# Loads of the first head issued among the last stores of the projection, and the last stores split over two queues

## The edit

`load_head` can now load a range of groups (four batches each) and Q or K alone. SyncE's loop over pairs of batches ends three pairs earlier; behind the stores of each of the batches 10 to 13 it issues a quarter of the first half of head 0 (batches 0 to 7), after a wait that these batches have been stored. The stores of the last batch are divided anew: SyncE takes five, and ScalarE takes four, the values among them. Behind them the two queues load only the groups of batches 8 to 15. Head 0 then comes in 16 loads instead of 8, and the waits on `head_in` count so.

```diff
@@ -78,19 +78,22 @@
                      scr["e"][:, bass.ds(h, 1), :, at:at + EW].rearrange("l o d y -> (o d) l y")).then_inc(done, 16)
 
 
-def load_head(eng, scr, keep, h, hp, parts=(0, 1)):
+def load_head(eng, scr, keep, h, hp, parts=(0, 1), groups=(0, G), keys=(False, True)):
 
     def inc(dst, src):
         eng.dma_start(dst, src).then_inc(keep["head_in"][hp], 16)
 
-    one, half = bass.ds(h, 1), BG * DH
+    gs, bs = slice(*groups), slice(groups[0] * BG, groups[1] * BG)
+    of_q, of_k, half = bass.ds(h, 1), bass.ds(h + H, 1), BG * DH
     for hl in parts:
-        inc(keep["q_shift"][hp][:, hl], scr["qk"][hl, one].rearrange("o b d (r s) -> (o d r) b s", r=R))
-        inc(keep["q_rep"][hp][half * hl:half * hl + half],
-            scr["qk"][hl, one].rearrange("o (g b) d i -> (o b d) g i", g=G))
-        for twice in (0, 1):
-            inc(keep["k_rep"][hp][half * twice:half * twice + half, hl],
-                scr["qk"][hl, bass.ds(h + H, 1)].rearrange("o (g b) d i -> (o b d) g i", g=G))
+        if False in keys:
+            inc(keep["q_shift"][hp][:, hl, bs], scr["qk"][hl, of_q, bs].rearrange("o b d (r s) -> (o d r) b s", r=R))
+            inc(keep["q_rep"][hp][half * hl:half * hl + half, gs],
+                scr["qk"][hl, of_q, bs].rearrange("o (g b) d i -> (o b d) g i", b=BG))
+        if True in keys:
+            for twice in (0, 1):
+                inc(keep["k_rep"][hp][half * twice:half * twice + half, hl, gs],
+                    scr["qk"][hl, of_k, bs].rearrange("o (g b) d i -> (o b d) g i", b=BG))
 
 
 def project(nc, io, scr, keep, sb, pb, sem):
@@ -188,6 +191,7 @@
             .then_inc(out_done[par], 16)
 
     by_scalar = ((0, 2), (0, 3))
+    by_scalar_last = ((0, 2), (0, 3), (0, 1))
 
     def high_of(par, m):
 
@@ -207,13 +211,15 @@
     with nc.Block() as block:
         @block.sync
         def _(sp):
-            def store_qk(b, par):
+            def store_qk(b, par, last_one=False):
                 one = bass.ds(b, 1)
                 for m in range(2 * KD):
                     sp.wait_ge(qklo_ready, 2 * KD * b + m + 1)
                     for hl in (0, 1):
-                        if (hl, m) not in by_scalar:
+                        if (hl, m) not in (by_scalar_last if last_one else by_scalar):
                             store_rows(sp, b, par, hl, m)
+                if last_one:
+                    return
                 sp.wait_ge(v_stored, 2 * b + 2)
                 sp.dma_start(scr["v"][one].rearrange("o (t p) d -> p (o t) d", p=P), v_sb[:, par])\
                     .then_inc(out_done[par], 16)
@@ -243,14 +249,21 @@
                 load_positions(sp, scr, keep["e_shift"][hp], hp, keep["e_in"][hp])
             sp.wait_ge(rows_ready, 1)
             sp.dma_start(scr["rows"], rows[:, :, :]).then_inc(misc_done, 16)
-            with sp.Fori(0, B // 2) as bb:
+            with sp.Fori(0, B // 2 - 3) as bb:
                 for par in (0, 1):
                     store_qk(bb * 2 + par, par)
+            for par in (0, 1):
+                sp.wait_ge(out_done[par], 16 * OUTS * (1 + G * BG // 4))
+            for b, (hl, keys) in zip(range(B - 6, B - 2), ((0, False), (0, True), (1, False), (1, True))):
+                store_qk(b, b % 2)
+                load_head(sp, scr, keep, 0, 0, parts=(hl, ), groups=(0, G // 2), keys=(keys, ))
+            store_qk(B - 2, 0)
+            store_qk(last, 1, last_one=True)
 
             sp.wait_ge(misc_done, 16)
             for par in (0, 1):
                 sp.wait_ge(out_done[par], 16 * OUTS * (B // 2 + 1))
-            load_head(sp, scr, keep, 0, 0, parts=(0, ))
+            load_head(sp, scr, keep, 0, 0, parts=(0, ), groups=(G // 2, G))
 
         @block.scalar
         def _(act):
@@ -275,7 +288,7 @@
                                                  scale=mods[:, KD * CA + k, bass.ds(b, 1)])
                 last_.then_inc(h_ready, 1)
 
-            def qkv_out(i, par):
+            def qkv_out(i, par, last_one=False):
                 b = 2 * i + par
                 act.wait_ge(out_done[par], (i + 1) * 16 * OUTS)
                 for m in range(2 * KD):
@@ -292,8 +305,14 @@
                     nc.scalar.copy(v_sb[:, par, 2 * j:2 * j + 2], v_ps[:, j]).then_inc(v_stored, 1)
                     if j == 0:
                         act.wait_ge(qkhi_ready, 2 * KD * (b + 1))
-                        for hl, m in by_scalar:
+                        for hl, m in by_scalar_last if last_one else by_scalar:
+                            if m < KD:
+                                act.wait_ge(qklo_ready, 2 * KD * b + m + 1)
                             store_rows(act, b, par, hl, m)
+                if last_one:
+                    act.wait_ge(v_stored, 2 * b + 2)
+                    act.dma_start(scr["v"][bass.ds(b, 1)].rearrange("o (t p) d -> p (o t) d", p=P), v_sb[:, par])\
+                        .then_inc(out_done[par], 16)
 
             act.wait_ge(pos_in, 32)
             nc.scalar.mul(wpos_hi[:, :, :], wpos[:, :, :], WS).then_inc(whi_ready, 1)
@@ -330,10 +349,10 @@
             qkv_out(B // 2 - 2, 1)
             norm_out(last, 1)
             qkv_out(B // 2 - 1, 0)
-            qkv_out(B // 2 - 1, 1)
+            qkv_out(B // 2 - 1, 1, last_one=True)
             for par in (0, 1):
                 act.wait_ge(out_done[par], 16 * OUTS * (B // 2 + 1))
-            load_head(act, scr, keep, 0, 0, parts=(1, ))
+            load_head(act, scr, keep, 0, 0, parts=(1, ), groups=(G // 2, G))
 
         @block.gpsimd
         def _(pool):
@@ -687,7 +706,7 @@
 
             with pool.Fori(0, H // 2) as hh:
                 for hp in (0, 1):
-                    pool.wait_ge(head_in[hp], 16 * LOADS * (hh + 1))
+                    pool.wait_ge(head_in[hp], 16 * LOADS * (hh + 2 - hp))
                     alone(pool, passage_pool)
                     with pool.Fori(0, S // (2 * QS)) as k:
                         for slot in (0, 1):
@@ -818,7 +837,7 @@
             pe.wait_ge(fill_ready, FILLS)
             for hh in range(H // 2):
                 for hp in (0, 1):
-                    pe.wait_ge(head_in[hp], 16 * LOADS * (hh + 1))
+                    pe.wait_ge(head_in[hp], 16 * LOADS * (hh + 2 - hp))
                     pe.wait_ge(e_in[hp], 16 * R * (hh + 1))
                     alone(pe, passage_pe)
                     for cp in range(NCH):
```

## The program it belongs to

```python
h = _layernorm(x) * (1 + ca) + sa
Q, K, V = (split_heads(h @ W + b) for W, b in ((Wq, bq), (Wk, bk), (Wv, bv)))
E = (rel_sinusoidal_enc(T, D) @ Wpos + bpos).reshape(2 * T - 1, H, dh)
att = softmax((Q @ K.T + rel_to_abs(Q @ E.T)) / sqrt(dh))
x = x + ga * (merge_heads(att @ V) @ Wo + bo)
h = _layernorm(x) * (1 + cb) + sb
x = x + gb * ffn(h)          # router takes 4 of 16 blocks per row
```

## Baseline

| what | value |
|---|---|
| time, median of 3 runs (lowest to highest) | 2193.43 us (2193.17 to 2195.12) |
| the profiled execution, its own time | 2193.11 us |
| its span | 2191.3 us |
| TensorE matmul busy | 2093.7 us, 96% of the span |
| VectorE busy | 1712.2 us, 78% |
| ScalarE busy | 1109.0 us, 51% |
| GpSimd busy | 1028.2 us, 47% |

### Profiler output for the unedited kernel

How to read it: one execution, slowest core, us unless ns; L and a number is a source line. 1 busy time by engine, 2 the same in 40 slices (tenths; PEclk the granted TensorE clock), 3 DMA queues, 4 the chain that set the end, 5 groups by cost and what they waited for, 6 DMA issues and landing times. The chain is left out here.

```text
span 2191.3 us, 95992 instructions
## 1 busy us (share of the span) xinstructions
PE 2093.7 (96%) x41952; PEld 1003.6 (46%) x41968; DVE 1712.2 (78%) x2219; ACT 1109.0 (51%) x2095; POOL 1028.2 (47%) x1339
## 2 busy tenths in 40 slices
PE   7995999999999999999999999999997499999998
PEld 4562333333333333333333333333333266666665
DVE  5774888888888888888888888888885577777775
ACT  3563555555555555555555555555553244444444
POOL 2332666666666666666666666666662000000000
PEclk9997999999999999999999999999999699999999
DMA  5778121232322323123221232212100422222320
GB/s 156 233 238 175 23 51 24 47 48 39 53 24 48 47 38 54 24 48 47 39 53 24 48 48 41 51 24 48 24 14 15 144 68 82 82 82 78 84 86 32
DMA packets 313227, 141.48 MB, mean 65 GB/s; under 512 B 213764, under 2 KB 298372, under 8 KB 312756
## 3 DMA queue, kind: packets, MB, share of 16 engines
q1 hardware_dynamic: 294676, 118.47, 26.3%
q10 hardware_dynamic: 18208, 17.68, 2.7%
HBM read 91.44 MB, written 44.66 MB: 62 GB/s over the span
## 5 line engine op out<-in xcount | busy, mean ns | idle before, releaser
L780 PE MATMUL s_ps<-e_shift,stat_e 128*32 128x512 f16 x12288 | 848.8, 382 | 3.0 <-POOL stat_e L684 3.0
L746 DVE TENSOR_REDUCE neg_max<-s_ps 128x2 f32<-128x1024 f32 x512 | 627.1, 1225 | 246.7 <-PE s_ps L796 246.2
L680 POOL TENSOR_TENSOR stat_k<-q_rep,mask_b 128x128 f16<-128x128 f16 x1024 | 479.0, 499 | 512.4 <-PE s_ps L796 506.6
L712 ACT ACTIVATE probs<-s_ps,shift 128x512 f32<-128x512 f32 x1024 | 647.5, 683 | 48.6 <-ACT shift L708 1.5
L752 DVE STREAM_TRANSPOSE pt<-probs 128x1024 f32<-128x1024 f32 x513 | 633.2, 1234 | 0.0
L684 POOL TENSOR_TENSOR stat_e<-q_shift,mask_r 128x1024 f16<-128x1024 f16 x256 | 484.8, 1894 | 0.0
L780 PEld LDWEIGHTS s_ps<-e_shift,stat_e 128*32 128x32 f16 x12288 | 281.4, 96 | 438.5 <-issue 201.0
L812 PE MATMUL o_ps<-pt,vq 32*32 32x256 f32 x16992 | 393.9, 388 | 26.1 <-DVE pt L741 22.4
L708 ACT ACTIVATE shift<-neg_max 128x2 f32<-128x2 f32 x512 | 104.2, 204 | 617.0 <-DVE neg_max L746 617.0
L780 PE MATMUL s_ps<-k_rep,stat_k 128*32 128x512 f16 x4096 | 398.4, 379 | 0.0
L1049 POOL TENSOR_TENSOR rstd<-vare,half 128x4 f32<-128x4 f32 x16 | 16.1, 1006 | 427.9 <-DVE vare L1091 427.9
(11 more groups left out here) (156 smaller groups left out, 1853.2 us busy)
## 6 DMA issues: line engine op xcount, KB each, us to landing
k_rep<-qk_scratch SPq DMA_DIRECT2D x62, 256.0 KB, 5.2
qk_scratch<-qk SPq DMA_DIRECT2D x96, 128.0 KB
x_in<-in_x SPq DMA_DIRECT2D x19, 512.0 KB, 6.0
o_scratch<-o_acc SPq DMA_DIRECT2D x68, 128.0 KB, 3.6
v_scratch<-v_sb SPq DMA_DIRECT2D x16, 512.0 KB
vq<-v_scratch SPq DMA_DIRECT2D x64, 128.0 KB, 4.4
inv<-inv_scratch SPq DMA_DIRECT2D x32, 256.0 KB
pv<-o_scratch SPq DMA_DIRECT2D x32, 256.0 KB
```

Of the source, the lines that this page charges most:

```text
L680: last_ = nc.gpsimd.tensor_tensor(stat_k[:, slot, u], q, m, ALU.mult)
L712: nc.scalar.activation(probs[:, pp, u * T:(u + 1) * T], s_ps[:, pp, u], ACT.Exp, bias=shift[:, pp, u:u + 1], scale=SOFT).then_inc(exp_done, 1)
L746: nc.vector.tensor_reduce(neg_max[:, pp], s_ps[:, pp], AX.X, ALU.max, negate=True)\
L780: last_ = nc.tensor.matmul(s_ps[32 * g:32 * g + 32, half, u], stat(g), moving(g), start=start, stop=stop, skip_group_check=True)
```

## A guess before measuring

One chain of transfers, not TensorE, was taken to bound the kernel where the change acts. 2193.4 - 7 (earlier scores) + 1.5 (projection) gave about 2188.0 us, likely between 2185.3 and 2191.5.

## Measured

The edit hardly moved the run time (-0.25%).

| | before | changed |
|---|---|---|
| time, median (lowest to highest; 14 runs each) | 2195.05 us (2192.9 to 2203.39) | 2189.72 us (2186.6 to 2196.23) |
| ratio to the kernel before, 95% interval | | 0.9975 (0.9965 to 0.9984) |
| span of the profiled execution | 2191.3 us | 2186.7 us |

The change makes the kernel 0.25% faster, about 5.5 us. The 14 runs of before include those measured beside the changed kernel, which is why their median is not that of the first table.

The account below looks back on a forecast made before the run.

Parts of the forecast that it names:

- GpSimd's staging: Before the first scores: loads land near 196, so its 3.8 us end at about 200, under the fills; scores near 201.4.
- The issue of the loads at the end: ScalarE's half of head 0's loads: half as much left, so issue shrinks from 3.9 us to about 2.
- The last store would land 2 to 2.5 us earlier: Last batch's stores: with one row store and the values off SyncE, the last lands near 188.4.
- The projection would lose 1.5 us to the added loads: Batches 10 to 13: eight added 128 KB loads leave little slack in ScalarE's buffer waits; 1.5 us charged.
- The strongest way to the other side: Last four batches: q_shift's small pieces delay stores, ScalarE waits some 2.5 us in each; 10 us lost, 2196.4 us.
- the saving ahead of the scores: From the last batch's stores to attention's first scores: scores begin near 201.4 instead of 208.54, 7 us gained.

## Afterwards

### Why the prediction was right in its total, with three terms mis-sized

The forecast was 2188.0 us from 2193.4, 0.25% faster; measured was a ratio of 0.9975 (0.9965 to 0.9984). The main cause of the gain is the early loads: with them alone the stretch from the first copy of the last batch's values to the first scores fell from 27.83 to 23.21 us and the kernel took 0.9983 of the time (0.9973 to 0.9993). With the divided stores alone it fell only to 27.07 us, and the time did not move (0.9999, 0.9987 to 1.001). What the stores add to the early loads is seen in the trace alone, 0.65 us.

- *GpSimd's staging (building `stat_k` and `stat_e` out of the loaded Q) would slip under the fills of the buffers, and the scores would follow TensorE's matmuls on filled-in dummy values*: right. Before, GpSimd began 13.9 us after the loads started and TensorE waited 3.03 us for `stat_e`. In the changed kernel it began 199.91 - 191.75 = 8.2 us after their start, staged until 203.62, and the last fill, until 203.98, became what TensorE waits for. That margin is only 0.36 us. When TensorE was made to wait for two fills instead of five, the stretch fell by another 1.82 us, and the wait for `stat_e` was back with 2.31 us.
- *The issue of the loads at the end would shrink from 3.9 us to about 2*: too much. It went to 2.7 us (191.75 to 194.44), since the same number of transfers is issued and only their size is halved: ScalarE's two `k_rep` loads still took 1.42 us to issue (before 1.53), while its `q_rep` load took 0.72 (before 1.82). The fills began 1.2 us sooner after the first load.
- *The last store would land 2 to 2.5 us earlier*: this step failed. Counted from the first copy of the last values, the values' store was issued 5.28 us later before and 2.82 after, so 2.46 us earlier. But from its issue to the start of the loads that wait for it took 6.27 us instead of 4.79, and only 0.98 us were left. The row stores still under way came no faster over two queues: from 183 to 187 us the DMA engines were 0.54 busy in both kernels and moved 178 GB/s before and 175 after. What was left then all but filled the engines, 0.92 busy from 187 to 189 us before and 0.99 from 188 to 190 after (rows below), and in the changed kernel both queues shared them there: ScalarE's transfers took 73% of the engines' time and SyncE's 25%. The Trainium skill says so in "DMA: Bandwidth & Descriptors", section "Issuing engines are not separate DMA queues": transfers of different issuing engines run on the same 16 DMA engines and interleave. By that section of the Trainium skill a second queue saves only the time of issuing, and the trace agrees that it brought no more throughput, with the numbers just given. Why the engines stayed at 0.54 until 187 us, and what the values would have gained without row stores ahead of them in the same queue, was not tested. ScalarE also issues its three row stores ahead of its second copy of the values, which then came after 1.62 us of idling instead of 0.82.
- *The projection would lose 1.5 us to the added loads*: this charge was wrong, it lost nothing. From the first copy of batch 10's values to that of batch 15's it took 180.71 - 138.22 = 42.49 us before and 182.66 - 140.16 = 42.50 after. The loads did make the DMA engines busier, 0.83 from 140 to 160 us instead of 0.71, and ScalarE did wait once for a store of two batches earlier, for 0.48 us; TensorE stayed busy through it.
- *The strongest way to the other side, four such waits of 2.5 us each*: did not come; it was one, of 0.48 us.

So the saving ahead of the scores was 5.27 us where 7 were forecast: 0.98 by the earlier landing, 1.19 by the shorter issue and 3.10 between the first fill and the first scores, and only the last of the three was about as large as forecast. The cost was 0 where 1.5 were charged. The two errors all but cancel, and the spans hold two more terms that were not forecast: 1.95 us lost near the start, and 1.28 us won behind the first scores. That the total came out so close is luck.

The rows behind this. First, of the kernel before, the windows view from 183 to 189 us and the first copy of batch 10's values:

```profile
183.00:187.00 4.00, 0.00 (x0) 0.00 (x0) 0.00 (x0) 0.00 (x0) 0.00 (x0) 0.80 0.54 178
187.00:189.00 2.00, 0.00 (x0) 0.00 (x0) 0.00 (x0) 0.00 (x0) 0.00 (x0) 0.50 0.92 316
```

```profile
138.22 0.58 ACT L292 COPY v_sb<-v_ps 128x512 f32<-128x512 f32 x1 [0.62 <-PE v_ps L490]
```

Then, of the changed kernel, the windows view from 183 to 187, from 188 to 190 and from 140 to 160 us, the copy of batch 10's values, and ScalarE's one wait in the timeline:

```profile
183.00:187.00 4.00, 0.93 (x9) 0.59 (x6) 0.00 (x0) 0.83 (x2) 0.00 (x0) 1.00 0.54 175
```

```profile
188.00:190.00 2.00, 0.00 (x0) 0.00 (x0) 0.00 (x0) 0.00 (x0) 0.00 (x0) 0.50 0.99 288
```

```profile
140.00:160.00 20.00, 20.00 (x137) 13.41 (x135) 16.82 (x48) 12.95 (x23) 6.28 (x4) 1.00 0.83 261
```

```profile
140.16 0.58 ACT L305 COPY v_sb<-v_ps 128x512 f32<-128x512 f32 x1 [0.62 <-PE v_ps L509]
...
161.63 1.73 ACT L299 ACTIVATE qk<-qk_ps,bias 128x256 f16<-128x256 f32 x4 [0.48 <-DMA v_scratch<-v_sb]
```

### What to carry to other kernels

At a boundary between stages, look for loads that wait for the last store though they read only early ones: moving half of them into a stage bound by TensorE, whose DMA engines were 0.71 busy, won 4.6 us in the trace and cost that stage nothing (42.50 us for its last five batches with both parts of the change, before 42.49). Spreading the last stores over a second queue brings their issue forward, but not their landing by as much: 2.46 us became 0.98 here, with the transfers of both queues on the same engines, 0.99 busy. And once the load is out of the way, ask what now ends last: here it was a fill that ended 0.36 us after the staging, and waiting only for the fills that are read first gave another 1.8 us in the trace.

### What the runs showed of the hardware that was not expected

TensorE's clock answered to work that computes nothing of use. In all five profiled executions the granted clock was 0.50, the lower of its two levels, when the dummy values began, and how soon it rose went with how TensorE reached the scores. In the kernel before, the dummy values ended 3.03 us before the scores, and from the first scores to the first row maximum it took 212.86 - 208.54 = 4.32 us, at a granted clock of 0.52 on average. In the changed kernel the dummies ran straight into the scores, the clock rose earlier (0.62 over this stretch), and it took 3.84 us; with the early loads alone, where they did so too, it took 208.84 - 205.33 = 3.51 us (0.68). With the shorter wait for fills the dummies ran early, TensorE idled for 2.31 us, and it took 4.35 us again (0.50); with the divided stores alone it idled for 3.11 us and took 4.32 (0.50). So some 0.5 to 0.8 us of what is won by starting early depends on TensorE not idling just before.

```profile
212.86 1.23 DVE L746 TENSOR_REDUCE neg_max<-s_ps 128x2 f32<-128x1024 f32 x1 [8.66 <-PE s_ps L796]
```

```profile
208.84 1.22 DVE L765 TENSOR_REDUCE neg_max<-s_ps 128x2 f32<-128x1024 f32 x1 [4.75 <-PE s_ps L815]
```

The clock also fell once more near the start of the changed kernel. From 48 to 50 us it was 0.50, after TensorE had idled for 2.52 us; in the kernel before it stayed at 1.00 after 2.52 us of idling too. The length of the gap alone did not decide it: ahead of the third batch the clock fell to 0.50 in the kernel before after 2.96 us of idling, and in the run with the shorter wait for fills it stayed at 1.00 there after 3.36 us. What the early fall cost is not shown. From the first batch's copy to the second's it took 13.07 us instead of 11.38, but ScalarE then idled in both kernels, for 8.99 and 8.08 us, until the stores of the first batch had landed, and the end of that wait is what came 1.95 us later and stayed so. Whether the lower clock moved this landing too, by way of the second batch's transfers, which were issued some 1 us later beside it, stays open. The profiled executions of the three other variants fell to 0.50 from 48 to 50 us as well, and their projections ended 1.3 to 1.4 us later than that of the kernel before. Whether this belongs to the new code or to chance stays open too: there is one profiled execution of the kernel before.
